# A selective-scan kernel: first convolution tap and series square on ScalarE, skip weight as a diagonal in the scan's products

## What was changed

The first tap with the convolution's bias is one activation for each half on ScalarE (`tap`), at lag 4 as the other taps. The series `e * (1 + e * (e/3 - 1/2))` is rewritten as `e * ((e - 3/4)^2 / 3 + 13/16)`. ScalarE computes the square (`sp_q`), and VectorE does one addition and product, instead of three instructions. The step `skip`, in which ScalarE scaled `xs` by `D_skip`, is gone. In the scan, the first products on TensorE that bring `xs` into PSUM take a diagonal matrix of `D_skip` for each half in place of the identity. For that the PSUM sums are split by half of the channels and no longer by batches, in the heads and in the first tiles of the rest.

```diff
+THIRD_ROOT = 3.0 ** -0.5
-        dser, dmask = m.take(NH, T), m.take(NH, T, dtype=I32)
+        dser, dmask = m.two(NH, T), m.take(NH, T, dtype=I32)
...
         def steps_act(act):
-            def skip(b, s):
-
-                act.wait_ge(dtx_ok, b + 1)
-                for h in range(NH):
-                    nc.scalar.activation(both(xs, b)[:, h, :], both(xs, b)[:, h, :], ACT.Copy,
-                                         scale=vec[:, V_D + h:V_D + h + 1]).then_inc(y_ok, 1)
-            return setup, sp_a, sp_e, sp_l, rows, skip
+            def sp_q(b, s):
+
+                act.wait_ge(dt_exp, b + 1)
+                freed(act, dt_sel, b, 2)
+                apart(act)
+                nc.scalar.activation(dser[s], both(dt, b), ACT.Square, scale=THIRD_ROOT,
+                                     bias=series_at[:, :]).then_inc(dt_ser, 1)
+            return setup, sp_a, sp_e, sp_l, sp_q, rows
...
         def steps_dve(dve):
-            def series(b, s):
+            def small(b, s):
                 freed(dve, dt_sel, b, 1)
                 dve.wait_ge(dt_exp, b + 1)
-                nc.vector.tensor_scalar(dser, both(dt, b), 1.0 / 3, -0.5, ALU.mult, ALU.add).then_inc(dt_ser, 1)
                 nc.vector.tensor_scalar(dmask, both(dt, b), SERIES_BELOW, None, ALU.is_lt).then_inc(dt_mask, 1)
 
-            def series_end(b, s):
-                dve.wait_ge(dt_ser, 3 * b + 1)
-                nc.vector.tensor_tensor(dser, dser, both(dt, b), ALU.mult).then_inc(dt_ser, 1)
-                dve.wait_ge(dt_ser, 3 * b + 2)
-                nc.vector.scalar_tensor_tensor(dser, dser, 1.0, both(dt, b), ALU.add, ALU.mult).then_inc(dt_ser, 1)
-                dve.wait_ge(dt_ser, 3 * b + 3)
+            def series(b, s):
+
+                dve.wait_ge(dt_ser, b + 1)
+                nc.vector.scalar_tensor_tensor(dser[s], dser[s], 0.8125, both(dt, b), ALU.add, ALU.mult).then_inc(
+                    ser_ok, 1)
+                dve.wait_ge(ser_ok, b + 1)
                 dve.wait_ge(dt_mask, b + 1)
                 dve.wait_ge(dt_log, b + 1)
                 apart(dve)
-                nc.vector.copy_predicated(dlog[s], dmask, dser).then_inc(dt_sel, 1)
+                nc.vector.copy_predicated(dlog[s], dmask, dser[s]).then_inc(dt_sel, 1)
...
         def start_act(act):
+            def tap(b, s):
+
+                act.wait_ge(in_ev, b + 1)
+                for h in range(NH):
+                    nc.scalar.activation(both(xs, b)[:, h, :], xpad[s][:, h, 0:T], ACT.Identity,
+                                         scale=convw_s[:, h * KC:h * KC + 1],
+                                         bias=vec[:, V_CB + h:V_CB + h + 1]).then_inc(tap_ok, 1)
...
-            pipelined(act, (c_e, 5), (norm_in.act_square, 1), (c_l, 5), (evict, 0), (c_s, 5), (pad, 3),
-                      (norm_in.act_rstd, 1), (setup, 6), (sp_a, 6), (rows, 6), (sp_e, 6), (sp_l, 6),
-                      (skip, 9))
+            pipelined(act, (c_e, 5), (tap, 4), (norm_in.act_square, 1), (c_l, 5), (evict, 0), (c_s, 5), (pad, 3),
+                      (norm_in.act_rstd, 1), (setup, 6), (sp_a, 6), (rows, 6), (sp_e, 6), (sp_l, 6), (sp_q, 6))
...
         def start_dve(dve):
             def conv(b, s):
-                for k in range(KC):
+                for k in range(1, KC):
                     for h in range(NH):
                         tap = convw_s[:, h * KC + k:h * KC + k + 1]
                         x_k, to = xpad[s][:, h, k:k + T], both(xs, b)[:, h, :]
-                        if k == 0:
-                            a = nc.vector.tensor_scalar(to, x_k, tap, vec[:, V_CB + h:V_CB + h + 1], ALU.mult,
-                                                        ALU.add)
+                        if k == 1:
+                            dve.wait_ge(tap_ok, b * NH + (h + 1))
                         else:
-
-                            dve.wait_ge(conv_tap, b * 7 + (NH * k + h - 1))
-                            a = nc.vector.scalar_tensor_tensor(to, x_k, tap, to, ALU.mult, ALU.add)
+                            dve.wait_ge(conv_tap, b * 5 + (NH * (k - 2) + h + 1))
+                        a = nc.vector.scalar_tensor_tensor(to, x_k, tap, to, ALU.mult, ALU.add)
...
-            pipelined(dve, (relu, 7), (norm_in.dve_scale, 3), (series, 7), (norm_in.dve_center, 1),
-                      (series_end, 7), (conv, 4), (total, 7), (silu, 5), (times_x, 7), (setup, 6))
+            pipelined(dve, (relu, 7), (norm_in.dve_scale, 3), (small, 7), (norm_in.dve_center, 1),
+                      (series, 7), (conv, 4), (total, 7), (silu, 5), (times_x, 7), (setup, 6))
...
         def scan_pe(pe):
             def add_head(x):
                 if x.k == 0:
-                    for q in range(2):
-                        nc.tensor.matmul(bank[6 + q][:, 0:B * HEAD], ident[:, :], x.tokens(xs, q), start=True,
+                    pe.wait_ge(s_set, 10)
+                    for h in range(NH):
+                        nc.tensor.matmul(bank[6 + h][:, 0:B * HEAD], s_skipD[h], x.tokens(xs, h), start=True,
                                          stop=False)
                 until(pe, "out", x.k + 1)
-                for q in range(2):
-                    mm = nc.tensor.matmul(bank[6 + q][:, 0:B * HEAD], ident[:, :], x.half(s_w[x.w], q),
+                for h in range(NH):
+                    mm = nc.tensor.matmul(bank[6 + h][:, 0:B * HEAD], ident[:, :], x.log_half(s_w[x.w], h),
                                           start=False, stop=(x.k == NS - 1))
...
             def add_first(x):
-                    nc.tensor.matmul(bank[6 + q][:, 0:NH * REST], ident[:, :], xs[:, 2 * x.i + q, :, HEAD:],
-                                     start=True, stop=False)
+                    nc.tensor.matmul(bank[6 + q][:, 0:2 * REST], s_skipD[q], x.rest(xs, q), start=True, stop=False)
...
         def scan_dve(dve):
-            dve.wait_ge(s_set, 8)
+            for h in range(NH):
+                nc.vector.tensor_scalar(s_skipD[h], ident[:, :], vec[:, V_D + h:V_D + h + 1], None,
+                                        ALU.mult).then_inc(s_set, 1)
+            dve.wait_ge(s_set, 10)
```

More of the change, by code:

```diff
@@ L137, in build_program @@
         xph = sb("xph", [32, 1])
+        series_at = sb("series_at", [P, 1])
         lane = sb("lane", [P, 2], BF16)
@@ L287, in build_program @@
         (w_mm, w_ev, bias_ok, xp_mm, bcf_ev, dt_mm, dt_abs, dt_exp, dt_log, dt_relu, dt_ser, dt_mask, dt_sel, dt_ok,
-         dtx_ok, xph_ok, y_ok) = (sem(n) for n in (
+         dtx_ok, xph_ok, tap_ok, ser_ok) = (sem(n) for n in (
              "w_mm", "w_ev", "bias_ok", "xp_mm", "bcf_ev", "dt_mm", "dt_abs", "dt_exp", "dt_log", "dt_relu",
-             "dt_ser", "dt_mask", "dt_sel", "dt_ok", "dtx_ok", "xph_ok", "y_ok"))
+             "dt_ser", "dt_mask", "dt_sel", "dt_ok", "dtx_ok", "xph_ok", "tap_ok",
+             "ser_ok"))
         bc_kept = [sem(f"bc_kept{s}") for s in range(2)]
@@ L311, in setup @@
                 pe.wait_ge(w_ev, NH)
-                pe.wait_ge(bias_ok, 1)
+                pe.wait_ge(bias_ok, 2)
             def rows(b, s):
@@ L342, in setup @@
                     nc.scalar.copy(wdt[:, a, :], bank[(4, 7)[a]][:, 0:NH * P]).then_inc(w_ev, 1)
-                act.wait_ge(bias_ok, 1)
+                act.wait_ge(bias_ok, 2)
                 act.wait_ge(xph_ok, 3)
@@ L389, in setup @@
                 dve.wait_ge(xph_ok, 2)
+                nc.vector.memset(series_at[:, :], -0.75 * THIRD_ROOT).then_inc(bias_ok, 1)
                 dve.wait_ge(late_in, 16 * len(LATE))
@@ L432, in times_x @@
                 nc.vector.tensor_tensor(both(dtx, b), both(dt, b), both(xs, b), ALU.mult).then_inc(dtx_ok, 1)
-            return setup, relu, series, series_end, total, times_x
+            return setup, relu, small, series, total, times_x
         def start_sync(sp):
@@ L524, in c_s @@
                 nc.scalar.activation(both(dtx, b), both(dtx, b), ACT.Exp, scale=-1.0).then_inc(c_sig, 1)
-            setup, sp_a, sp_e, sp_l, rows, skip = steps_act(act)
-            pipelined(act, (c_e, 5), (norm_in.act_square, 1), (c_l, 5), (evict, 0), (c_s, 5), (pad, 3),
-                      (norm_in.act_rstd, 1), (setup, 6), (sp_a, 6), (rows, 6), (sp_e, 6), (sp_l, 6),
-                      (skip, 9))
+            setup, sp_a, sp_e, sp_l, sp_q, rows = steps_act(act)
+            act.wait_ge(pads_ok, 2)
+            pipelined(act, (c_e, 5), (tap, 4), (norm_in.act_square, 1), (c_l, 5), (evict, 0), (c_s, 5), (pad, 3),
+                      (norm_in.act_rstd, 1), (setup, 6), (sp_a, 6), (rows, 6), (sp_e, 6), (sp_l, 6), (sp_q, 6))
         def start_dve(dve):
@@ L555, in silu @@
                 nc.vector.tensor_tensor(both(xs, b), both(xs, b), both(dtx, b), ALU.mult).then_inc(x_ok, 1)
-            setup, relu, series, series_end, total, times_x = steps_dve(dve)
-            pipelined(dve, (relu, 7), (norm_in.dve_scale, 3), (series, 7), (norm_in.dve_center, 1),
```

(30 more changed lines are left out.)

## What the kernel has to compute

```python
# 16 batches of T = 272 tokens, 128 channels; DI = 256 inner channels (2 halves of 128), DS = 16 states, K = 4
h = tokens(x, txt)                                     # patch embedding, then the text
x = layernorm(h)
xz = x @ in_w.T + in_b                                 # x_ and z, 256 channels each
x_ = depthwise_conv(x_, conv_w, 4 taps) + conv_b
x_ = x_ * sigmoid(x_)
B_s, C_s, r = split(x_ @ xp_w.T + xp_b)
dt = softplus(r @ dt_w.T + dt_b)
dA = exp(dt * A);  dB = dt * B_s
y  = sum(scan(dA, dB * x_) * C_s) + D_skip * x_        # the scan over T, for each channel and state
...                                                    # gate by z, out projection, layernorm, mixture of 8 experts
```

## Baseline

| what | value |
|---|---|
| profiled execution, device time | 756.35 us |
| its span | 754.5 us |
| busy over the span: PE, DVE, ACT, POOL | 518.9, 474.3, 334.9, 314.9 us |
| stage one, L402 on VectorE for batch 0 starts | 44.24 us |
| for batch 10 | 140.12 us |
| for batches 13, 14 and 15 | 167.39, 173.43, 179.29 us |
| last `dt * x` (L432), start and duration | 184.29, 0.73 us |
| last skip (L378, two instructions), start and duration | 185.05, 0.93 us |
| last store of `dt * x` issued by SyncE, start and duration | 185.60, 0.62 us |
| first loads of the scan's rows issued by SyncE | 186.36 us |
| first product of the scan on GpSimd, after a wait for those rows | 191.90 us |

### Its profile

How to read it: one execution, slowest core, us unless ns; L and a number is a source line. 1 busy time by engine, 2 the same in 40 slices (tenths; PEclk the granted TensorE clock), 3 DMA queues, 4 the chain that set the end, 5 groups by cost and what they waited for, 6 DMA issues and landing times.

```text
span 754.5 us, 7950 instructions
## 1 busy us (share of the span) xinstructions
PE 518.9 (69%) x1998; PEld 328.8 (44%) x1999; DVE 474.3 (63%) x1093; ACT 334.9 (44%) x678; POOL 314.9 (42%) x261
## 2 busy tenths in 40 slices
PE   3997787654254437678788886345689787888781
PEld 3765554432132213233355543234466555555561
DVE  0679999998899999997146563456644343333210
ACT  1767777765333324354668875122033232222230
POOL 3000000000565437865043431112358888787875
PEclk9999999886555557999989998555799999999886
DMA  5423432424603034530300000553213333333323
GB/s 172 136 59 93 112 109 80 162 81 118 234 1 111 0 139 136 196 113 0 120 1 0 1 1 0 216 133 97 75 34 48 40 45 43 44 43 44 44 36 28
DMA packets 45952, 59.29 MB, mean 79 GB/s; under 512 B 10294, under 2 KB 38764, under 8 KB 45148
## 3 DMA queue, kind: packets, MB, share of 16 engines
q1 hardware_dynamic: 27808, 40.00, 16.6%
q0 software_dynamic: 12976, 17.99, 12.4%
q10 hardware_dynamic: 5132, 0.89, 0.7%
HBM read 38.25 MB, written 20.47 MB: 78 GB/s over the span
## 4 chain that ended last, share of the span: by engine, by line
DVE 26%; POOL 23%; issue 20%; PE 18%; DMA 6%; ACT 3%; DVEq 1%; SPq 1%; ACTq 0%; POOLq 0%
POOL out L1658 11%; POOL work L1648 5%; DVE work L1014 3%; DVE xs L550 3%; PE psum L227 2%; POOL work L1146 2%; PE psum L1268 2%; PE psum L477 2%; DMA out<-work 2%; DVE xs L1578 2%; DVE work L416 1%; POOL work L1165 1%; PE psum L1697 1%; DVE dt L427 1%; DVE work L402 1%
## 5 line engine op out<-in xcount | busy, mean ns | idle before, releaser
L1658 POOL DMA_INDIRECT out<-xs,work x64 | 100.7, 1574 | 27.3 <-issue 18.6
L1139 POOL TENSOR_TENSOR work<-dtx,work 128x544 f32<-128x544 f32 x16 | 20.3, 1268 | 186.7 <-DMA work<-bc_head 186.7
L1735 ACT ACTIVATE xs<-psum,vec 128x512 f32<-128x512 f32 x64 | 43.9, 687 | 104.2 <-PE psum L1687 102.8
L1635 DVE TENSOR_SCALAR_CACHE_REDUCE work<-psum,work 128x272 f32<-128x272 f32 x64 | 32.0, 501 | 86.7 <-PE psum L1628 86.7
L1648 POOL DMA_INDIRECT work<-x_rows,work x64 | 62.2, 972 | 30.4 <-issue 16.8
L1697 PEld LDWEIGHTS psum<-dt,xs 128*128 128x128 f32 x512 | 69.5, 213 | 3.2 <-issue 0.5
L1697 PE MATMUL psum<-dt,xs 128*128 128x128 f32 x512 | 69.4, 295 | 0.1
L796 PE MATMUL psum<-work,ident 128*128 128x272 f32 x64 | 34.9, 701 | 44.0 <-POOL work L1160 44.0
L871 ACT ACTIVATE psum<-first,vec 128x544 f32<-128x544 f32 (+1 forms) x28 | 24.9, 889 | 80.0 <-DVE first L1000 80.0
L1687 PE MATMUL psum<-work,dt 128*128 128x512 f32 x128 | 59.8, 593 | 0.8 <-DVE work L1638 0.8
L1628 PE MATMUL psum<-work 128*128 128x273 f32 x128 | 41.9, 422 | 11.0 <-DVE work L1618 9.8
(11 more groups left out here) (231 smaller groups left out, 1200.4 us busy)
## 6 DMA issues: line engine op xcount, KB each, us to landing
first<-patches_in SPq DMA_DIRECT2D x16, 432.0 KB, 3.4
dt<-w_in SPq DMA_DIRECT2D x2, 2048.0 KB, 9.6
dt_tab<-dt SPq DMA_DIRECT2D x16, 255.0 KB, 3.5
dt_tab<-dtx SPq DMA_DIRECT2D x16, 255.0 KB, 4.1
work<-bc_tab SPq DMA_DIRECT2D x8, 510.0 KB, 6.7
h_save<-work SPq DMA_DIRECT2D x1, 2176.0 KB, 8.0
work<-bc_head SPq DMA_DIRECT2D x2, 1088.0 KB, 10.4
work<-h_save SPq DMA_DIRECT2D x1, 2176.0 KB, 8.8
```

Of the source, the lines that this page charges most:

```text
L1658: pool.indirect_dma_start(out, bass.IndirectOffsetOnAxis(ap=idx[:, i:i + 1], axis=0), oute[u % 2][:, j, :], None, compute_op=ALU.add).then ...
L1735: nc.scalar.activation(hid[u % 2][:, f, :], bank[f][:, 0:UNIT], ACT.Gelu, bias=vec[:, V_B1 + u // 2 * FT + f:V_B1 + u // 2 * FT + f + 1]). ...
```

## Measured

Run time went down by 2.3%.

| kernel | median, us | runs | ratio to before | 95% interval |
|---|---|---|---|---|
| before | 756.37 | 4 | | |
| changed | 738.95 (735.54 to 740.42) | 4 | 0.9767 | 0.9736 to 0.9798 |

The changed kernel is faster by 17.4 us. The profiled execution took 740.42 us, its span is 738.4 us, against 754.5 us before.

The account below looks back on a forecast made before the run. VectorE bounds stage one before the change, ScalarE the full turns after it. Gains of 12.7 us (ten turns), 5.2 (to batch 13), 1.5 and 1.1 (last turns) sum to 20.5 us, giving 735.5 us, range 730 to 742.

Parts of the forecast that it names:

- Ten full turns: Stage one, ten turns: each falls from 9.59 to 8.3 us as ScalarE becomes the bound, 12.7 us gained.
- The new activations: ScalarE in stage one: takes two taps of about 0.45 us and a square of about 0.6 us per turn.
- the distance of 7.8 us taken as ScalarE's full turn: ScalarE, one L351 to the next: 7.8 us with nearly nothing holding it; added work makes 8.2 to 8.3 us.
- TensorE's turn, put at "some 7.5 us": Stage one: TensorE, 17.15 of 20 us busy, has turns of some 7.5 us, close behind ScalarE's.
- Batches 10 to 13: Three turns up to batch 13: nearly all 1.8 us per turn is saved, 5.2 us gained.
- VectorE stays the bound: Three turns up to batch 13: ScalarE has no evictions and norms left, so VectorE remains the bound; 5.2 us gained.
- Last turns: Last three turns of stage one: VectorE's chain loses 1.1 us each; 1.5 us gained together, 1.1 behind the last L402.
- half of VectorE's savings survives between two turns: Last turns: TensorE's products and L351 between two L402s keep about half of VectorE's 1.1 us; 1.5 us together.
- The skip: ScalarE loses 0.92 us per turn; at the end hardly 0.1 us, because SyncE's stores end at 186.22 anyway.
- The route to a slower kernel: Stage one: three nearly full engines wait in turn, TensorE's clock falls, turns 9.9 us, about 759 us; chance 0.02 slower.

## Review

### Why the prediction was right in its cause, and where its sum was too high

The prediction was 735.5 us (range 730 to 742), the measured time 738.95 us.

**The main cause: each turn of stage one had been VectorE's, and it shrank until ScalarE became full.** The turn fell from 9.58 to 8.24 us. About 1.8 us of instructions left VectorE's turn, but only 1.34 us were gained, because ScalarE, busy 14.86 of 20 us before, is then busy 19.39 of 20, and VectorE waits for its square (0.36 us in a turn). That ScalarE sets the new turn was shown by giving it work: with the skip put back, two activations of 0.92 us in a turn, the turn was 9.02 us and the kernel took 750.67 us, although TensorE and VectorE became emptier. (The tenth turn, 10.39 us, alone was longer for another reason: TensorE's slow products.) With the tap put back on VectorE the turn was 8.46 us, with the series back 8.92 us, and VectorE was the full engine in both.

**Ten full turns: predicted 12.7 us gained, measured 13.4.** The forecast turn was 8.3 us, the measured one 8.24. Two errors nearly met. The new activations were underestimated: the two taps take 1.10 us in place of 0.9 and the square 0.73 in place of 0.6, while the distance of 7.8 us taken as ScalarE's full turn held waits (0.26 and 0.19 us stand in its timeline) that the fuller engine no longer has. That the sum came out at 8.3 is in part luck. TensorE's turn, put at "some 7.5 us" from its 17.15 busy us of 20, doesn't follow from that row, which gives 8.2 us of a turn of 9.59 at a granted clock of 0.91; in the changed kernel, at a granted clock of 1.00, it is 7.5 us (18.09 of 20), so the step held. The Trainium skill, "ScalarE: Activation LUTs", section "What ACT_TABLE_LOAD costs", gives an activation 186 ns and 0.833 ns per element, and 93 ns more for each operand that is a pointer to one value per partition. By this page the tap, with scale and bias of that kind, would be estimated at 0.60 us and the square, with one, at 0.73; the trace agrees with 0.597 and 0.731 us.

**Batches 10 to 13: predicted 5.2 us gained, measured 2.9.** The step that failed was that VectorE stays the bound once ScalarE has no evictions and norms left. It did so for one turn of three (7.75 us). In the turn before (8.11) ScalarE was still full at its beginning and VectorE waited 0.57 us for the square. The third turn (8.57) goes back to TensorE. Idle for 4.05 us before the in projection (L489), it worked at a lower clock (granted clock 0.76 from 140 to 160 us, a mean between the levels of 1.2 and 2.4 GHz); its eight products for `dt` (L332) took 3.45 us in place of 2.00. VectorE then waited 0.23 us just before this turn, and 0.36 and 0.91 us in it, for what ScalarE makes of them:

```profile
139.19 2.18 PE L489 MATMUL psum<-xn,inw_s 128*128 128x272 f32 x4 [4.05 <-DVE xn L261]
...
141.16 3.45 PE L332 MATMUL psum<-xs,wdt 128*128 128x272 f32 x8
...
144.74 0.87 ACT L354 ACTIVATE dt<-psum,dt_bias 128x272 f32<-128x272 f32 x2 [2.39 <-PE psum L332]
145.64 0.91 DVE L407 TENSOR_SCALAR work<-psum,dt_bias 128x272 f32<-128x272 f32 x2 [0.23 <-ACT dt L354]
...
148.27 0.72 DVE L419 SCALAR_TENSOR_TENSOR work<-work,dt 128x544 f32<-128x544 f32 x1 [0.91 <-ACT work L382]
```

The Trainium skill, "TensorE: Matmul & The Clock Gate", Part 1, states that the engine falls to 1.2 GHz after idling; the trace agrees, by these durations.

**Last turns: predicted 2.6 us gained, measured 0.1.** The step that failed was that half of VectorE's savings survives between two turns. The last piece, from batch 15's L407 (the first step of VectorE's turn) to the last product, did shrink by the forecast 1.1 us (5.73 to 4.59). But the turn before it grew from 5.86 to 6.91 us. Two things filled it. The square stands on ScalarE behind the logarithm, so the chain from the end of the exponential to the selection, 2.5 us before, is still 2.4: work moved off one engine into a queue on the same path. And TensorE's products ran longer at its lower level: it was idle for 5.45 us before batch 14's products for `dt`, against 4.32 before the change; these took 3.97 us against 3.09, and the four for B and C behind them 2.02 against 1.73. With the square put ahead of the logarithm this stretch fell from 17.53 to 15.86 us; of that, about 0.5 us in batch 14 is the square's place and 0.9 TensorE's products, which ran faster in that profile. With the series back on VectorE it was 18.22 us: the last piece grew by 1.2 us, and the turns before it by nothing, even shrank by 0.5 with faster products of TensorE. So of the 1.1 us that the series takes off each turn, only that behind the last L407 counts.

**Start to batch 0: not in the forecast, 3.15 us lost.** Of it 0.9 us is the tap, which on ScalarE stands ahead of the eviction and the norm's square that TensorE awaits while the pipeline fills: from the start of the second embedding to ScalarE's first step on `dt` it took 26.41 us before the change and with the tap put back, and 27.31 to 27.33 us in the three other kernels with the tap on ScalarE, in which the clock rose early. The two readings, with the tap put back and with the square first:

```profile
16.76 1.74 PE L481 MATMUL psum<-first 128*128 128x144 f32 x12
...
43.17 0.86 ACT L354 ACTIVATE dt<-psum,dt_bias 128x272 f32<-128x272 f32 x2 [2.95 <-PE psum L332]
```

```profile
17.31 1.74 PE L481 MATMUL psum<-first 128*128 128x144 f32 x12
...
44.62 0.86 ACT L354 ACTIVATE dt<-psum,dt_bias 128x272 f32<-128x272 f32 x2 [2.35 <-PE psum L332]
```

(Their whole starts, 45.2 to 45.5 us against 44.07 with the tap put back, differ by more because TensorE's first product also came up to 0.5 us later.) The other 2.2 us is TensorE's clock, which rose one embedding later (3.25 us in place of 1.74 for the second one, in two profiles of two): 2.5 us, less 0.24 because its first product came earlier (11.13 us against 11.37). Why it rises later is open, and so it isn't shown that this part belongs to the change.

**The skip: predicted to give hardly 0.1 us at the end, and otherwise counted as room on ScalarE.** Removed alone from the kernel before it gave a ratio of 1.0014 (0.9989 to 1.0040). In the changed kernel its 0.92 us is worth 0.8 us in each turn.

**The sum.** The terms give 13.3 us in stage one, where 20.5 was forecast. The remaining 2.8 us of the profile's gain arose behind stage one, and so can't be credited: the same kernel in a second profile needed 570.6 us for that part against 566.7 in the first, and the kernel before 569.5. The second set of runs gave the changed kernel 742.62 us, ratio 0.9795. So the 17.4 us of the medians hold some of that spread, and the forecast of 20.5 us for stage one was 7 us too high, more than the 3 us by which the whole time missed. That the time came so near is in part luck.

The route to a slower kernel, three nearly full engines waiting for each other, appeared only in small: TensorE kept a granted clock of 1.00 from 60 to 120 us (before the change it was 0.91 from 80 us on), and turns there stayed at 8.2 to 8.3. It showed once with the skip put back, in the turn of 10.39 us.

### What to carry to other kernels

When work moves between engines in a pipeline, compute both engines' new turns from durations of the same kind of instruction (the same operands, not only the same size) and take the longer; what is moved beyond the crossing point is worth nothing until the other engine is relieved, and a relief that is worth nothing alone, as the skip here, can be worth most of a microsecond a turn afterwards. Reckon the filling and the draining of a pipeline separately: there the chain through one batch counts, and an instruction that only changes its engine, and stands behind another in the new queue, shortens nothing. Before crediting a gain of some microseconds, see in which stretch it arose, and how much untouched stretches differ between profiles of one kernel.

### What was not expected of the hardware

- An activation of 128x272 took 0.475 us when it read PSUM and had a bias per partition (L510), and 0.597 us when it read SBUF and had scale and bias per partition (L519); one of 128x544 took 0.639 us as an exponential without such a bias (L361) and 0.731 as a square with one (L382).
- TensorE's first embedding took 3.10 to 3.25 us in all profiles and the second 1.74 in all but the two of the changed kernel, 3.25. The granted clock reads 1.00 in the stretch from 16 to 20 us of both kinds: at the start of a run the durations tell of the lower level where the column does not.
- The work behind stage one, 567 to 571 us, differs by 3.9 us between two profiles of one kernel (566.7 and 570.6 us).
